# Two chunks out of phase in an unrolled order, and the last layer from a transposed x with centred weights

## The edit

The order is no longer a loop: each engine has a written list of all its stages for all 8 chunks, and the waits are computed from these lists. Two chunks are in flight at different levels, each with all its 16 batches (`STREAMS` now counts chunks). Level 1 keeps four units of 512 columns and level 2 two; level 3 has two units of 336 columns by position rather than by batch; level 4 has one unit of 512 columns for each step where there were two of 256. The high, low and gate tiles exist once for each chunk in flight.

The post part is new. x is also given transposed (`x_lanes`), so x + h is added with features on the partitions, and no transpose is made. Its upper part is made on ACT ("uh") and its lower part on DVE ("ul"). One product per batch ("w") multiplies it with four matrices side by side: the centring matrix and the three weights after centring on both sides, so its result has mean zero. ACT squares and sums the first quarter ("sq"), GpSimd makes the reciprocal root, and ACT scales all four quarters by it ("ev"). The adjacency is applied after the weights, to four batches at once ("a"); its diagonal part is a multiply and add on DVE ("rr"). The norm statistics of DVE are replaced by sums of squares ("ss"), and the second scaling is on DVE ("o").

```diff
-TURN = [
-    ("L", 1, 0, 0, 0), ("T", 0, 8), ("eT", 0, 8), ("H", 1, 0, 0, 0), ("stats1", 0, 2),
...
-    with eng.Fori(0, seg.turns) as n:
-        for k, stage in enumerate(seg.stages):
-            run(seg, n, k, stage)
+ORDER = {
+    "PE": """
...
+        x/1.320:5712 r/1.320 x/0.430:3064 x/1.321:5712
+        r/1.321 r/0.430 gy/2.0:23 x/1.400:571 gk/2.0:23 gz/3.0:45 x/1.410:0671 r/1.410 gh/3.0:23 x/2.100:450
...
+def units(level):
+    return 4 if level == 1 else 1 if level == 4 else 2
...
     # PE, post part
-    # T: two transposing matmuls a batch (h_hi, h_lo by the identity)
-    nc.tensor.matmul(o, xn_hi[:, b0 + j, :], a_hi, start=True, stop=False)
-    nc.tensor.matmul(o, xn_hi[:, b0 + j, :], a_lo, start=False, stop=False)
-    last = nc.tensor.matmul(o, xn_lo[:, b0 + j, :], a_hi, start=False, stop=True)
...
-    for part in range(3):
-        last = nc.tensor.matmul(sums(seg, k, nb)[:, j, :], zk[:, b0 + j, part, :],
-                                wl1_sb[:, part, :], start=part == 0, stop=part == 2)
+    # w, one batch
+    nc.tensor.matmul(ps[:, bank, :], u_hi[:, :, b], hi, start=True, stop=False)
+    nc.tensor.matmul(ps[:, bank, D:4 * D], u_hi[:, :, b], lo, start=False, stop=False)
+    nc.tensor.matmul(ps[:, bank, :], u_lo[:, :, b], hi, start=False, stop=True)
+    # a, four batches
+    nc.tensor.matmul(o, part_r[:, :], bl_parts[:, :].unsqueeze(1).broadcast_to([128, QUAD, D]),
+                     start=True, stop=False)
+    nc.tensor.matmul(o, adj3[:, 1, :], gs[:, slot, :, 2, :], start=False, stop=False)
+    nc.tensor.matmul(o, adj3[:, 2, :], gs[:, slot, :, 3, :], start=False, stop=True)
     # ACT
-    nc.scalar.activation(zk[:, b0:b0 + 2, :, :]..., ps[:, bank:bank + 2, 0:3 * T], ACT.Copy)
-    last = nc.scalar.activation(dst[:, b, :], src[:, b, :], ACT.Identity,
-                                bias=shift[norm][:, b:b + 1], scale=rstd[norm][:, b:b + 1])
+    nc.scalar.activation(junk_act[:, b % (2 * QUAD), :], ps[:, bank, 0:D], ACT.Square,
+                         scale=D ** -0.5, accum_out=ssq1[:, b:b + 1])             # sq
+    nc.scalar.activation(gs[:, slot, b % QUAD, :, :], ps[:, bank, :], ACT.Copy,
+                         scale=rstd1[:, b:b + 1])                                 # ev
+    nc.scalar.activation(u_hi[:, :, some], xt[:, :, some], ACT.Copy)              # uh
     # DVE
-    last = nc.vector.bn_stats(stats[:, b, :], (u if kind == "stats1" else v)[:, b, :])
-    nc.vector.tensor_copy(xn_hi[:, some, :], xn[:, some, :])
-    nc.vector.tensor_tensor(out=xn_lo[:, some, :], in0=xn[:, some, :], in1=xn_hi..., op=ALU.subtract)
+    nc.vector.tensor_tensor(out=xt[:, :, some], in0=xt[:, :, some], in1=h32[c % STREAMS][:, :, some],
+                            op=ALU.add)                                           # u
+    nc.vector.tensor_tensor(out=u_lo[:, :, some], in0=xt[:, :, some], in1=u_hi..., op=ALU.subtract)  # ul
+    nc.vector.scalar_tensor_tensor(out=v[:, some, :], in0=gs[:, slot, :, 1, :], scalar=adj_diag[:, 0:1],
+                                   in1=gs[:, slot, :, 0, :], op0=ALU.mult, op1=ALU.add)              # rr
+    nc.vector.tensor_tensor(out=v[:, some, :], in0=sums, in1=v[:, some, :], op=ALU.add)              # vv
+    for b in range(QUAD * q, QUAD * (q + 1)):                                                        # ss
+        last = nc.vector.tensor_tensor_reduce(out=junk_dve[...], in0=v[:, b, :], in1=v[:, b, :],
+                                              scale=1.0 / D, scalar=0.0, op0=ALU.mult, op1=ALU.add,
+                                              accum_out=ssq2[:, b:b + 1])
+    nc.vector.tensor_tensor(out=v[:, some, :], in0=v[:, some, :],
+                            in1=rstd2[:, some].unsqueeze(2).broadcast_to([T, QUAD, D]), op=ALU.mult)  # o
```

More of the change, by code:

```diff
@@ L30 @@
 STREAMS = 2
-SB = CB // STREAMS
+HALF = CB // 2
+QUAD = 4
 BANK = 512
@@ L35 @@
 WARM_UP = 12
+GSLOTS = 2
 GI, GF, GG, GO = range(4)
[L39 to L45, removed]
-TURN = [
[13 rows of a table removed]
-        ("bias", 0, 8), ("bias", 8, 8),
[15 rows of a table removed]
[L88 to L99, removed]
@@ L103 @@
-EPILOGUE = [
[12 rows of a table removed]
[L116 to L171, removed]
-}
@@ L174 @@
[L174 to L188, removed]
@@ new lines, in parse, with gates_of @@
+def parse(text):
+    tokens, banks = [], {}
+    for word in text.split():
+        name, _, at = word.partition(":")
+        kind, _, of = name.partition("/")
+        chunk, _, what = of.partition(".")
+        token = (kind, int(chunk) if chunk else None, what)
+        tokens.append(token)
+        banks[token] = [int(b) for b in at]
+    return tokens, banks
+TOKENS = {engine: parse(text)[0] for engine, text in ORDER.items()}
+BANKS = parse(ORDER["PE"])[1]
+def gates_of(what):
+    return (GG, GI, GO) if what[1] == "0" else (GG, GI, GF, GO)
@@ new lines, in signals @@
+def signals(kind, what):
+    if kind in ("x", "r"):
+        n = len(gates_of(what))
+        return {"gates": 0 if kind == "x" and n == 4 else n}
+    if kind == "c":
+        return {"c_ready": 1, "fc_ready": 0 if what[1] == "0" else 1}
+    if kind == "h":
+        return {"h_new": 1} if what == "430" else {"h_new": 1, "h_hi_done": 1, "h_done": 1}
+    if kind == "xg":
+        return {f"xg_loaded{what}": 16}
+    if kind == "st":
+        return {f"stored{int(what[0], 16) // QUAD}": 16}
+    if kind == "ld" and what in "234":
+        return {f"lstm_loaded{what}": 32}
+    return {
[13 rows of a table added]
+               "post": {"post_loaded": 32}}.get(what),
+    }[kind]
@@ new lines, in cumulate @@
+def cumulate():
+    count, totals = {}, {}
+    for tokens in TOKENS.values():
+        for token in tokens:
+            count[token] = {}
+            for name, n in signals(token[0], token[2]).items():
+                totals[name] = totals.get(name, 0) + n
+                count[token][name] = totals[name]
+    return count, totals
+COUNT, TOTALS = cumulate()
+def units(level):
+    return 4 if level == 1 else 1 if level == 4 else 2
+UNITS = [f"{p}{s}{u}" for p in range(1, LEVELS + 1) for s in range(p) for u in range(units(p))]
@@ new lines, in slot_of, with cell_of, earlier, before @@
+def slot_of(what):
+    return UNITS.index(what) % 2
+def cell_of(what):
+    return int(what[2]) % 2
+def earlier(chunk, what, same):
+    k = UNITS.index(what)
+    for j in range(k - 1, -1, -1):
+        if same(UNITS[j]) == same(what):
+            return chunk, UNITS[j]
+    for j in range(len(UNITS) - 1, -1, -1):
+        if same(UNITS[j]) == same(what):
+            return chunk - STREAMS, UNITS[j]
+def before(what):
+    p, _, u = (int(d) for d in what)
+    return {2: [f"10{u}", f"10{u + 2}"], 3: ["210", "211"][:u + 1], 4: ["320", "321"]}[p]
@@ new lines, in reader, with last_users @@
+def reader(token, j):
+    kind, chunk, what = token
+    if kind in ("x", "r"):
+        return ("act", chunk, what + GATE_NAMES[gates_of(what)[j]]), "acts"
+    by, name = {"gz": ("ez", "z_ready"), "gh": ("eh", "h1_ready"), "gy": ("ey", "y_ready"),
+                "gk": ("el", "h2_ready"), "w": ("ev", "g_ready"), "b0": ("bb", "bias_made"),
+                "b1": ("bc", "bias_made"), "wp": ("ws", "post_made")}.get(kind, ("vv", "v_ready"))
+    return (by, chunk, what), name
+def last_users():
+    found, users = {}, {}
+    for token in TOKENS["PE"]:
+        for j, bank in enumerate(BANKS[token]):
+            found[token, j] = users.get(bank)
+            users[bank] = reader(token, j)
+    return found
@@ L273, in build, with piece @@
+LAST_USERS = last_users()
+def piece(kind, chunk, b):
+    for token in COUNT:
+        if token[0] == kind and token[1] == chunk:
+            b0, n = (int(d, 16) for d in token[2])
+            if b0 <= b < b0 + n:
+                return token
+def build(nc, x, xt_all, adj_t, w_ih, w_hh, b_ih, b_hh, wg0, bg0, wg1, bg1, w_l1, b_l1, out):
     fp32, fp32r, fp16 = mybir.dt.float32, mybir.dt.float32r, mybir.dt.float16
-    ALU, ACT = mybir.AluOpType, mybir.ActivationFunctionType
-    segments = make_segments()
+    ALU, ACT, AXIS = mybir.AluOpType, mybir.ActivationFunctionType, mybir.AxisListType
@@ L308, in build @@
         bias2 = sb("bias2", [T, D])
-        ident = sb("ident", [D, D], fp16)
-        minus_half = sb("minus_half", [T, CB])
+        centre = sb("centre", [D, D])
+        part = sb("part", [D, D])
+        part_r = sb("part_r", [D, D], fp32r)
+        wl_sb = sb("wl_sb", [D, 3, D])
+        wl_sum = sb("wl_sum", [D, 3])
+        wl_hi = sb("wl_hi", [D, 4, D], fp32r)
+        wl_lo = sb("wl_lo", [D, 3, D], fp32r)
+        bl_rows = sb("bl_rows", [128, D])
+        bl_sum = sb("bl_sum", [128, 1])
@@ L352, in build @@
-        masks_made = sem("masks_made")
-        split_done = sem("split_done")
-        warm_made = sem("warm_made")
-        bias_ps = sem("bias_ps")
-        bias_made = sem("bias_made")
-        def value(seg, n, name, k=None):
```

(276 more changed lines are left out.)

909 lines of the change are left out of this document (414 added, 495 removed), and 52 rows, old and new, of tables (EPILOGUE, TURN, n).

## The computation

```python
# B = T = D = 128; x is (B, T, D), adj (T, T)
def layernorm(x):                       # over the last axis, eps 1e-5, no scale or shift
    ...
# layer 0
h = relu(einsum('ts,bsh->bth', adj, x @ Wg0 + bg0))
h = relu(einsum('ts,bsh->bth', adj, h @ Wg1 + bg1))
for p in range(1, 5):                   # windows of p positions, LSTM of level p over each
    nw = 128 // p
    last = lstm_last(Wih[p-1], Whh[p-1], bih[p-1], bhh[p-1],
                     h[:, :nw*p].reshape(B*nw, p, 128))    # gates i, f, g, o; last hidden state
    h = h.at[:, arange(nw)*p + p-1].set(last.reshape(B, nw, 128))
xn = layernorm(x + h)
# layer 1
adj_0, adj_1, adj_2 = diag(adj), triu(adj, 1), tril(adj, -1)
g = einsum('bjf,kfo->kbjo', xn, W)      # three products per batch
out = adj_0 @ g[0] + adj_1 @ g[1] + adj_2 @ g[2] + bias    # per batch
return layernorm(xn + out)
```

## The kernel as it stood

| | |
|---|---|
| median of three runs | 818.37 us (818.36 to 818.78) |
| profiled execution | 817.86 us, span 816.1 us |
| TensorE matmul (PE) busy | 760.7 us, 93% |
| VectorE (DVE) busy | 643.7 us, 79% |
| ScalarE (ACT) busy | 558.9 us, 68% |
| GpSimd (POOL) busy | 54.5 us, 7% |
| granted TensorE clock, mean | 0.977 |
| DVE norm statistics (L700), 256 instructions | 56.8 us |
| DVE xn high and low part (L730, L732), 60 instructions | 33.4 us |
| ACT normalisation, 128x128 (L568), 247 instructions | 104.1 us |
| ACT gates 128x512 / 128x256 (L549), mean of one | 685 / 474 ns |
| ACT copy of "K" out of PSUM (L536), 64 instructions | 48.4 us |

### One profiled run, no edit

The page is one execution under the profiler, slowest core; times in us unless marked ns, Lnnn a source line. Parts: engine busy times, 40 slices in busy tenths (PEclk is TensorE's granted clock), DMA queues, the critical chain, the costliest instruction groups (busy, mean ns, idle before and its releaser), DMA issues.

```text
span 816.1 us, 15758 instructions
## 1 busy us (share of the span) xinstructions
PE 760.7 (93%) x5280; PEld 592.2 (73%) x5280; DVE 643.7 (79%) x1507; ACT 558.9 (68%) x1153; POOL 54.5 (7%) x32
## 2 busy tenths in 40 slices
PE   8998999998999979999799997999999999699956
PEld 6655975797568965789657896478975798368856
DVE  3687798875988768887688776897798878877786
ACT  1865677657686576856768576775787659694744
POOL 0000001010010101001010010100101000100122
PEclk9999999999999999999999999999999999999969
DMA  7200020001200012000120001200020001100011
GB/s 223 103 1 1 2 104 1 1 2 53 104 0 0 0 52 103 0 0 0 52 103 0 0 0 53 103 0 0 0 104 1 1 2 53 53 0 2 1 52 52
DMA packets 7256, 28.23 MB, mean 35 GB/s; under 512 B 1057, under 2 KB 1953, under 8 KB 5281
## 3 DMA queue, kind: packets, MB, share of 16 engines
q1 hardware_dynamic: 7200, 27.61, 9.4%
HBM read 19.22 MB, written 8.39 MB: 34 GB/s over the span
## 4 chain that ended last, share of the span: by engine, by line
PE 57%; DVE 23%; ACT 10%; issue 8%; DMA 1%; POOL 1%; DVEq 0%; SPq 0%; POOLq 0%; ACTq 0%
PE ps L902 10%; PE ps L928 6%; PE ps L929 6%; PE ps L930 6%; ACT gate L549 5%; PE ps L940 4%; PE ps L942 4%; PE ps L941 4%; DVE h_new L780 4%; PE ps L867 3%; PE ps L858 3%; PE ps L890 3%; PE ps L892 3%; PE ps L891 3%; DVE cell L759 3%
## 5 line engine op out<-in xcount | busy, mean ns | idle before, releaser
L549 ACT ACTIVATE gate<-ps,gate_bias 128x256 f32<-128x256 f32 (+2 forms) x624 | 304.3, 562 | 61.5 <-PE ps L942 29.9
L557 ACT ACTIVATE tanh_c<-cell 128x256 f32<-128x256 f32 (+2 forms) x176 | 90.1, 512 | 127.3 <-DVE cell L759 66.6
L928 PE MATMUL ps<-h_hi,wih_hi 128*128 128x256 f16 (+2 forms) x528 | 163.7, 310 | 12.1 <-DVE h_lo L789 10.2
L929 PE MATMUL ps<-h_lo,wih_hi 128*128 128x256 f16 (+2 forms) x528 | 162.9, 309 | 0.0
L930 PE MATMUL ps<-h_hi,wih_lo 128*128 128x256 f16 (+2 forms) x528 | 162.8, 308 | 0.0
L780 DVE TENSOR_TENSOR h_new<-gate,tanh_c 128x256 f32<-128x256 f32 (+2 forms) x176 | 95.3, 542 | 62.3 <-ACT tanh_c L557 61.7
L940 PE MATMUL ps<-prev_hi,whh_hi 128*128 128x256 f16 (+2 forms) x384 | 115.9, 302 | 5.7 <-DVE prev_lo L789 5.7
L941 PE MATMUL ps<-prev_lo,whh_hi 128*128 128x256 f16 (+2 forms) x384 | 115.8, 301 | 0.0
L942 PE MATMUL ps<-prev_hi,whh_lo 128*128 128x256 f16 (+2 forms) x384 | 115.8, 301 | 0.0
L502 POOL TENSOR_TENSOR rstd<-var,minus_half 128x16 f32<-128x16 f32 (+1 forms) x22 | 53.0, 2409 | 755.8 <-DVE var L630 755.8
L902 PE MATMUL ps<-wl_sb,zk 128*128 128x128 f32 x768 | 89.5, 275 | 0.0
(11 more groups left out here) (83 smaller groups left out, 1260.3 us busy)
## 6 DMA issues: line engine op xcount, KB each, us to landing
xg<-x SPq DMA_DIRECT2D x16, 512.0 KB, 4.7
xr<-x SPq DMA_DIRECT2D x8, 1024.0 KB, 6.6
out<-v SPq DMA_DIRECT2D x7, 1024.0 KB, 4.8
wih_sb<-w_ih SPq DMA_DIRECT2D x4, 256.0 KB, 5.8
whh_sb<-w_hh SPq DMA_DIRECT2D x3, 256.0 KB, 7.1
out<-v SPq DMA_DIRECT2D x1, 512.0 KB, 2.6
out<-v SPq DMA_DIRECT2D x2, 256.0 KB, 2.0
wl_sb<-w_l SPq DMA_DIRECT2D x1, 192.0 KB, 5.7
```

Source lines behind the costliest of these rows:

```text
L549: nc.scalar.activation(gate[unit][g][:, 0:w], ps[:, seg.banks[k][j], 0:w], ACT.Tanh if g == GG else ACT.Sigmoid, bias=gate_bias[:, p - 1, ...
L557: nc.scalar.activation(tanh_c[unit][:, 0:w], cell[unit][:, 0:w], ACT.Tanh).then_inc(S["tanhc"], 1)
L928: nc.tensor.matmul(o, w_hi[:, g, :], x_hi, start=True, stop=False)
L929: nc.tensor.matmul(o, w_hi[:, g, :], x_lo, start=False, stop=False)
```

## Timing with the edit

The kernel now needs 7.7% less time.

The changed kernel takes 755.21 us (754.36 to 756.33, four runs) against 818.37 us before; the ratio is 0.9229, with a 95% interval of 0.9213 to 0.9245. The profiled execution took 754.36 us, with a span of 752.6 us and a mean granted clock of 0.994 in place of 0.977.

A forecast was written before the change was run, and what follows sets the result against it. The prediction took TensorE to bound the kernel: 818 us less 53 us of work and 16 us at the loop edge made about 749 us. It forecast 745 us, with a range of 715 to 778 us.

The forecast's parts named there:

- TensorE bounds the kernel, and will need about 705 us: Whole kernel: TensorE's work and few holes make the time; it needs about 705 us after, and neither VectorE nor ScalarE overtakes it.
- The transposes, K and O cost 21 us per chunk: Work removed per chunk: transposes about 2 us, 48 three-part products of 384 columns 8.3 us, 96 other matmuls 10.7 us.
- w, the product with four matrices side by side, costs 10.1 us per chunk: New post part: 16 batches per chunk, each 0.23 + 0.17 + 0.23 us on TensorE, 10.1 us in all.
- a, the adjacency applied to four batches at once, costs 4.4 us per chunk: New post part: four groups per chunk, each 0.23 us plus two full fp32 matmuls of 0.43 us, 4.4 us in all.
- So 53 us of work go: TensorE work removed less work added: 6.6 us less per chunk, 53 us in all.
- The edge of the loop gives 16 us: Unrolling removes the loop edge, where TensorE stood 16.5 us in four turns; about 16 us saved.
- Epilogue and start stay near what they are: Beginning and end of the kernel: time there should stay about the same, with no gain in the sum.
- A little may be won where two chunks cover each other: Two chunks at different levels may cover each other's chains; a little gain, given no size.
- The way to the other side, slow weight loads: Strided weight loads of w, 384 at 0.6 us extra, add about 150 us: about 840 us; slower by over 0.2%: 0.04.
- VectorE at 580 to 600 us, ScalarE some way below TensorE: Busy times after: VectorE 580 to 600 us; neither engine overtakes TensorE, though both may set the pace in dense post stretches.

## Looking back

### Why the prediction was right, and which of its steps missed

The main cause, stated outright: the gain of 63.2 us is mostly empty and slow TensorE time that went away (about 46 us), and to a lesser part work (about 17 us). Work is here the matmuls at the usual distance from one start to the next, and what the distances go beyond it are called holes. Of the empty and slow time, the edge of the hardware loop was the largest single piece shown: with the five looped turns written out and nothing else changed, the kernel before took 793.2 us in place of 817.9, 24.7 us less. The other 38 us (793.2 to 755.2) did not come from the new last part alone. With the new last part and whole chunks as units, all written out by a plain greedy order but with one chunk's LSTM at a time, the kernel took 798.1 us, about 5 us more than the old one written out. With two chunks out of phase under the same greedy rule it took 765.9 us, 32.3 us less, and with the changed kernel's own order and banks for the same instructions 755.2 us, 10.6 us less again. No run gave the old last part two chunks out of phase, so whether the phases need the new last part stays open.

Point by point:

- *TensorE bounds the kernel, and will need about 705 us.* The bound is right, the 705 us are not: it was busy for 731.5 of 752.6 us after, by the two prices below that were too low. Moving the rounding of x + h from ScalarE to VectorE, some 10 to 15 us of busy time on each, left the time at 756.4 us. But with 32 fp32 products left out, 27.5 us of TensorE work at 0.86 us each, and the order kept, the time fell by 14.3 us only.
- *The transposes, K and O cost 21 us per chunk.* Right: 32 transposing matmuls at 0.0625 us, 48 at 0.1745 us and 96 records at 0.112 us are 2.0 + 8.4 + 10.7 = 21.1 us. (48 x 0.17 is 8.2 and not 8.3, which changes nothing.)
- *w, the product with four matrices side by side, costs 10.1 us per chunk.* A little too low. Each batch took 0.70 us and not 0.63, so 11.2 us a chunk. Its three weight loads read u with a stride of 16 elements and take 300 to 310 ns, where packed ones took 188 ns, which is the likely reason. The Trainium skill, "SBUF — State Buffer", the section on the DMA port swizzle, says that accesses which each cross into a new 16-byte line pay a penalty; the longer loads here agree with it, though no run packed them to test it.
- *a, the adjacency applied to four batches at once, costs 4.4 us per chunk.* This price failed. The prediction took 0.43 us for a full fp32 product of 512 columns, from a row of the old graph stage with eight records in 3.44 us. Those eight records were four products; each product is recorded twice and holds the engine for 0.86 us. So a costs 0.23 + 4 x 0.43 = 1.95 us for four batches, 7.8 us per chunk, and the 32 groups of four batches cost 27 us more than the sum had. By the Trainium skill, "FP8 and Floating Point Precision", "TensorE Precision Notes", true FP32 takes four passes through the array; 4 x 512 columns at 2.4 GHz are 0.853 us, an estimate that agrees with the 0.86 us measured.
- *So 53 us of work go.* Wrong by that: less 27 us for a and 9 us for w it is 17 us, and the timelines, added up by start-to-start distances, show 17 (749 - 732).
- *The edge of the loop gives 16 us.* Too low, at 24.7 us by the run with the loop written out, 22.3 of them at the four edges. The prediction counted the empty 4.2 us four times and left out what follows. In the 4 us after the first edge the granted clock was 0.50 and then 0.72, and products of 512 columns started every 0.43 us instead of 0.23. Over 8 us from the start of the gap it was 0.79 at each of the four.
- *Epilogue and start stay near what they are.* Wrong. With the loop written out in the kernel before, TensorE was idle for 11.1 us in the first 225 us and for 23.2 us after 625 us; in the changed kernel these are 1.4 and 16.0 us, and in the 400 us between both have under 4 us.
- *A little may be won where two chunks cover each other.* Mis-sized. Two chunks out of phase were worth 32.3 us under one greedy rule for the order. By the timelines, 17 us of them lie in the first 225 us, 10 in the steady part and 4 at the end. With its own order and banks in place of the greedy ones the kernel gained another 10.6 us, which the prediction has no term for, and one chunk at a time with the new last part was about 5 us slower than the old kernel written out, although it has about 17 us less work. So beyond the loop some 21 us of holes went where the sum had nothing; the two numbers for phase and order hold for the path taken here and not for each change by itself.
- *The way to the other side, slow weight loads.* It did not come: a load took 0.12 us more than a packed one and not 0.6, and a batch of w only 0.07 us more, 9 us in all. Its sum is also off: 749 us and 150 us more are 899 us, and not 840.
- *VectorE at 580 to 600 us, ScalarE some way below TensorE.* Right: 584.5 and 527.4 us. That both may set the pace in dense stretches shows in small: TensorE's largest wait in total was for ScalarE's scaled results, 7.9 us in five times.

So the sum of 749 us, called 745, was met within 10 us, and the measured 755.2 lies in the range, by two errors that nearly cancel: 36 us of gain too much in work (53 against 17), and about 30 us too little in holes (16 against 46: some 9 at the loop, some 21 at the start and the end). That the total came near is luck; the engine that bounds the kernel was seen rightly, and the sizes of its terms were not.

### What to carry to other kernels

A stage's price is the time its instructions of the source take, not its records: count the records of the profile against the source before a rate is carried to a new stage, above all for fp32 products. The edge of a hardware loop cost its empty time and the slow clock after it here, 5.6 us in all at each of four edges; where all turns fit, write them out first and alone, since it is one line and brought 40% of this gain. With TensorE busy for 97% of the span, work taken off it came back in part as holes: 27.5 us less work brought 14.3 us. The order and the banks of the same instructions were worth 10.6 us. And look at the start and the end of a kernel by themselves before they are called unchanged.

### What the runs showed of the hardware that was not expected

- An edge of the loop leaves TensorE without work for 4.1 to 4.2 us, and at the first one ScalarE for 4.54 us and VectorE for 4.68 us. The profile shows nothing that VectorE waited for ("issue"). The Trainium skill, "Advanced Engine Details and Errata", "Control Flow Timing", has some 108 ns for a compare and branch, which is far from what is seen here. The Trainium skill, "Runtime: NRT & Kernel Launch", "Instruction fetch mechanics", says that a taken branch whose target is out of the current window waits for a fetch of it. The written-out loop agrees with that, as its edge is gone, but no run looked at the fetch itself.
- A weight load with a stride of 16 fp32 elements took 1.6 times a packed one (305 and 188 ns), yet a batch of three products took only 0.07 us more than with the distances of packed ones: a load of 0.30 us from 594.54 us on ran beside the product that started at 594.54 us, and its own product started at 594.78 us.
- ScalarE's sum of squares comes with a second instruction that reads the sum out, 277 + 198 ns for 128 columns, and VectorE's with one of 81 ns after 287 ns.
